# Running counts of tokens: comparing the tokens of a chunk with each other and looking up a table of sums over chunks, in place of triangular products of one-hot rows

### What is the reference?

```python
def step(carry, xs):
    att, cor = carry
    it, rt, vt = xs                       # the token, its result, whether the token is valid (0 <= q < 75)
    att = att.at[rows, it].add(vt.astype(jnp.int32))
    cor = cor.at[rows, it].add((rt * vt).astype(jnp.int32))
    return ((att, cor), (att[rows, it], cor[rows, it]))
...
attempts, correct, valid = _running_counts(q, r)
mastery = correct / jnp.maximum(attempts, 1.0)
s_enc = skill_f[..., None] * skill_w + skill_b
n_enc = attempts[..., None] * att_w + att_b
m_enc = mastery[..., None] * mast_w + mast_b
tup = jnp.concatenate([s_enc, n_enc, m_enc], axis=-1)
traj = jnp.einsum('bsc,ec->bse', tup, proj_w) + proj_b
...
h = tokenizer(...); h = h + scan_layer(layernorm(h)); h = h + experts(layernorm(h))
```

### What does the change do?

Each token of a chunk is compared with all tokens of its chunk (the token rows are spread over 128 partitions by a transfer), times a triangle: 32 blocks of 128x128, made on VectorE. Small products of these with four value columns (valid, and the result in three bf16 parts) give the counts within the chunk. A table (skill, chunk) of the sums over the chunks before comes from 30 products of the one-hot rows with the value columns; it is split into bf16 parts and looked up by products with a transposed one-hot, which GpSimd makes. The fp32 one-hot products, the totals and the picking are gone. The experts' sums move from `z` to `big`, are made after the features are split, in four pieces, and the first two quarters of experts are fetched during the segments 8 to 11, by SP alone.

```diff
-        wall = z[:].rearrange("p (x l j) -> p x l j", x=NX, l=NL)
...
-        oh = big[:, 0:1200].bitcast(BF16).rearrange("p (c b s) -> p c b s", c=CB, b=B)
-        ohq = big[:, 1200:3600].rearrange("p (c b s) -> p c b s", c=CB, b=B)
-        prod = big[:, 3600:8400].rearrange("p (w c b s) -> p w c b s", w=2, c=CB, b=B)
+        qrow = big[:, 0:T].bitcast(I32)
+        oh = big[:, 4096:5296].bitcast(BF16).rearrange("p (c b s) -> p c b s", c=CB, b=B)
+        eq = big[:, 5296:7344].bitcast(BF16).rearrange("p (c t) -> p c t", c=NC)
         f36n = big[0:FR, 8400:10448].bitcast(BF16)
+        oht = big[0:NSK, 13648:15696].bitcast(BF16)
+        vr = big[:, 12624:12688].bitcast(BF16).rearrange("p (c v) -> p c v", v=4)
+        pp = big[0:NSK, 12688:12768].bitcast(BF16).rearrange("p (b c v) -> p b c v", b=B, v=5)
+        rem = big[:, 12768:12864].rearrange("p (v c) -> p v c", v=3)
+        prs = big[0:NSK, 12864:12928].rearrange("p (v b c) -> p v b c", v=2, b=B)
+        wall = big[:, 19456:23552].rearrange("p (x l j) -> p x l j", x=NX, l=NL)
...
+        def expert(eng, q, p, g, loaded):
+
+            e = eng.value_load(slot[0:1, ds(q * GQ + g, 1)], min_val=0, max_val=NX)
+            eng.dma_start(we[:, p * GQ + g, :, :], wsum[ds(e, 1)].rearrange("o i l j -> i (o l) j")
+                          ).then_inc(loaded, 16)
+
         def experts(eng, q, p, half):
 
...
-            sp.dma_start(cf[:, 0:NSK], consts[:, 0:NSK]).then_inc(s_iota, 16)
+            sp.dma_start(cf[:, 0:NSK + 1], consts[:, 0:NSK + 1]).then_inc(s_iota, 16)
+            sp.dma_start(qrow[:, 0:L], tokrow[:, 0:L].partition_broadcast(128)).then_inc(s_row[0], 16)
             sp.dma_start(cbf[:], constb.bitcast(BF16)).then_inc(s_cb, 16)
-            sp.dma_start(cm[:], cmask.bitcast(BF16)).then_inc(s_cm, 16)
-            sp.dma_start(cf[:, NSK:CFW], consts[:, NSK:CFW]).then_inc(s_con, 16)
+            sp.dma_start(qrow[:, L:T], tokrow[:, L:T].partition_broadcast(128)).then_inc(s_row[1], 16)
+            sp.dma_start(cf[:, NSK + 1:CFW], consts[:, NSK + 1:CFW]).then_inc(s_con, 16)
...
-            sp.wait_ge(wall_summed, 1)
+            sp.wait_ge(wall_summed, 4)
             sp.dma_start(wsum[0:NX].rearrange("x i l j -> i x l j"), wall).then_inc(wsum_stored, 16)
             sp.dma_start(wsum[NX], si[:]).then_inc(wsum_stored, 16)
 
             sp.wait_ge(route_step, 5)
             sp.wait_ge(wsum_stored, 32)
-            for q in range(2):
-                experts(sp, q, q, 0)
...
+                    if NSEG // 2 <= s < NSEG // 2 + 2 * GQ // CB_:
+                        e = blk - NSEG // 2 * CB_
+                        expert(sp, e // GQ, e // GQ, e % GQ, we_first[e // GQ])
...
-            pool.wait_ge(s_cm, 16)
-            pool.tensor_copy(cmf[:], cm[:]).then_inc(cmf_ready, 1)
-            pool.wait_ge(s_con, 16)
+            pool.wait_ge(s_iota, 16)
+            for i in range(4):
+                pool.wait_ge(s_row[i // 2], 16)
+                cols = slice(i * T // 4, (i + 1) * T // 4)
+                pool.tensor_scalar(oht[:, cols], qrow[0:NSK, cols], con("iotap", NSK), None, ALU.is_equal
+                                   ).then_inc(onehot_t, 1)
+
+            pool.wait_ge(part_step, 9)
             pool.wait_ge(si_ready, 1)
             pool.wait_ge(s_wall, 16)
-            pool.tensor_tensor(wall, wall, si[:].unsqueeze(1).to_broadcast([HID, NX, NL, HID]), ALU.add
-                               ).then_inc(wall_summed, 1)
-
-            pool.wait_ge(route_step, 5)
-            pool.wait_ge(wsum_stored, 32)
-            for q in range(2):
-                experts(pool, q, q, 1)
...
+            pool.wait_ge(route_step, 5)
+            pool.wait_ge(wsum_stored, 32)
...
-            act.wait_ge(tot_ready, 1)
-            act.activation(tot[:], ps[0:CB, 0, 0:B * NSK], ACT.Copy).then_inc(tot_sb, 1)
-
+            act.wait_ge(s_cb, 16)
+            act.activation(ps[:, 5, 0:128], cbn("tri"), ACT.Copy).then_inc(tri_ready, 1)
             act.preload_act_table_set("natural_log_exp_and_others")
-            act.wait_ge(tot_ready, 2)
-            act.activation(totr[:], ps[0:CB, 0, 256:256 + B * NSK], ACT.Copy).then_inc(tot_sb, 1)
...
-                if w == 1:
-                    act.wait_ge(wsum_stored, 32)
...
+            dve.wait_ge(tok_f, 1)
+            dve.tensor_scalar(val[:, 0, :], tf[:, 0, :], 0.0, None, ALU.is_ge).then_inc(feat, 1)
+            dve.wait_ge(feat, 1)
+            dve.scalar_tensor_tensor(ft[:, 3, :], tf[:, 0, :], float(NSK), val[:, 0, :], ALU.is_lt, ALU.mult
+                                     ).then_inc(feat, 1)
+            dve.wait_ge(feat, 2)
+
+
+            dve.tensor_copy(vr[:, :, 3], ft[:, 3, :]).then_inc(values, 1)
+            dve.tensor_tensor(rem[:, 0, :], tf[:, 1, :], ft[:, 3, :], ALU.mult).then_inc(values, 1)
+            dve.wait_ge(values, 2)
+            dve.tensor_copy(vr[:, :, 2], rem[:, 0, :]).then_inc(values, 1)
+            dve.wait_ge(values, 3)
+            dve.tensor_tensor(rem[:, 1, :], rem[:, 0, :], vr[:, :, 2], ALU.subtract).then_inc(values, 1)
+            dve.wait_ge(values, 4)
+            dve.tensor_copy(vr[:, :, 1], rem[:, 1, :]).then_inc(values, 1)
+            dve.wait_ge(values, 5)
+            dve.tensor_tensor(vr[:, :, 0], rem[:, 1, :], vr[:, :, 1], ALU.subtract).then_inc(values, 1)
+
             dve.wait_ge(s_iota, 16)
-            dve.wait_ge(tok_f, 1)
             iot = con("iota").unsqueeze(1).unsqueeze(1).to_broadcast([128, CB, B, NSK])
             qv = cb_view(tf[:, 0, :]).unsqueeze(3).to_broadcast([128, CB, B, NSK])
-            rv = cb_view(tf[:, 1, :]).unsqueeze(3).to_broadcast([128, CB, B, NSK])
             dve.tensor_tensor(oh, iot, qv, ALU.is_equal).then_inc(onehot, 1)
-            dve.wait_ge(onehot, 1)
-            dve.tensor_tensor(ohq, oh, rv, ALU.mult).then_inc(onehot_r, 1)
-
-            def counts(w, i):
-
-                n = min(3, CB - 3 * i)
-                dve.wait_ge(cum_ready, 6 * w + i + 1)
-                dve.tensor_tensor(prod[:, w, 3 * i:3 * i + n].rearrange("p c b s -> p (c b s)"),
-                                  ps[:, 1 + i, 0:n * B * NSK],
-                                  oh[:, 3 * i:3 * i + n].rearrange("p c b s -> p (c b s)"), ALU.mult
-                                  ).then_inc(cum_used, 1)
-
-            for i in range(6):
-                counts(0, i)
+            dve.memset(pp, 0.0).then_inc(split, 1)
+
+
+            def same(c):
+
+                dve.scalar_tensor_tensor(eq[:, c, :], qrow[:, c * 128:(c + 1) * 128], tf[:, 0, c:c + 1],
+                                         ps[:, 5, 0:128], ALU.is_equal, ALU.mult).then_inc(equal, 1)
+
+            dve.wait_ge(tri_ready, 1)
+            dve.wait_ge(s_row[0], 16)
+            for c in range(CB):
+                same(c)
...
-            dve.wait_ge(cum_used, 6)
-            dve.tensor_reduce(cb_view(ft[:, 1, :]), prod[:, 0], AX.X, ALU.add).then_inc(feat, 1)
-            dve.tensor_scalar(val[:, 0, :], tf[:, 0, :], 0.0, None, ALU.is_ge).then_inc(feat, 1)
-            dve.wait_ge(feat, 2)
-            dve.scalar_tensor_tensor(ft[:, 3, :], tf[:, 0, :], float(NSK), val[:, 0, :], ALU.is_lt, ALU.mult
-                                     ).then_inc(feat, 1)
-            dve.wait_ge(feat, 3)
-            dve.tensor_tensor(ft[:, 0, :], tf[:, 0, :], ft[:, 3, :], ALU.mult).then_inc(feat, 1)
+
+            ahead = ps[0:NSK, 2, 0:4 * NC].rearrange("p (b c v) -> p b c v", b=B, v=4)[:, :, 1:CB]
+            ppc = pp[:, :, 1:CB]
+            dve.wait_ge(before, 1)
+            dve.wait_ge(split, 1)
+            dve.tensor_copy(ppc[:, :, :, 0], ahead[:, :, :, 3]).then_inc(split, 1)
+            dve.tensor_reduce(prs[:, 0, :, 1:CB], ahead[:, :, :, 0:3], AX.X, ALU.add).then_inc(split, 1)
+            dve.wait_ge(split, 2)
+            dve.tensor_tensor(ppc[:, :, :, 1], ahead[:, :, :, 3], ppc[:, :, :, 0], ALU.subtract).then_inc(split, 1)
+            dve.wait_ge(split, 3)
+            dve.tensor_copy(ppc[:, :, :, 2], prs[:, 0, :, 1:CB]).then_inc(split, 1)
+            dve.wait_ge(split, 5)
+            dve.tensor_tensor(prs[:, 1, :, 1:CB], prs[:, 0, :, 1:CB], ppc[:, :, :, 2], ALU.subtract
+                              ).then_inc(split, 1)
+            dve.wait_ge(split, 6)
+            dve.tensor_copy(ppc[:, :, :, 3], prs[:, 1, :, 1:CB]).then_inc(split, 1)
+            dve.wait_ge(split, 7)
+            dve.tensor_tensor(ppc[:, :, :, 4], prs[:, 1, :, 1:CB], ppc[:, :, :, 3], ALU.subtract).then_inc(split, 1)
 
             dve.wait_ge(set1_sb, 1)
             dve.tensor_tensor(wpair[:], w2[:, 0:NF].unsqueeze(2).to_broadcast([E, NF, NF]),
                               w2[:, 0:NF].unsqueeze(1).to_broadcast([E, NF, NF]), ALU.mult).then_inc(pair_ready, 1)
-            counts(1, 0)
-            counts(1, 1)
-            dve.tensor_scalar(val[:, 0, :], ft[:, 1, :], 1.0, None, ALU.max).then_inc(feat, 1)
-            dve.wait_ge(feat, 5)
-            dve.reciprocal(val[:, 1, :], val[:, 0, :]).then_inc(feat, 1)
```

(174 more changed lines are left out.)

### What did one profiled run look like?

The page is one execution under the profiler, slowest core; times in us unless marked ns, Lnnn a source line. Parts: engine busy times, 40 slices in busy tenths (PEclk is TensorE's granted clock), DMA queues, the critical chain, the costliest instruction groups (busy, mean ns, idle before and its releaser), DMA issues.

```text
span 547.1 us, 7219 instructions
## 1 busy us (share of the span) xinstructions
PE 498.0 (91%) x2404; PEld 253.5 (46%) x2404; DVE 429.0 (78%) x459; ACT 389.7 (71%) x712; POOL 348.9 (64%) x182
## 2 busy tenths in 40 slices
PE   4995896999999989999999999999899899999996
PEld 2563544444443544444354444445444343365555
DVE  6416846889999999999998999999999999523231
ACT  2000467879889798888879888897988987665751
POOL 2023022768797988888788887878989887521230
PEclk9955566899999999999999999999999999999999
DMA  8104064434445345454445545545454543033541
GB/s 227 34 0 163 17 188 187 159 140 165 163 177 214 153 164 220 153 212 173 160 158 171 216 158 164 212 168 180 177 184 176 208 192 116 0 94 92 163 141 52
DMA packets 23120, 83.30 MB, mean 152 GB/s; under 512 B 3613, under 2 KB 12958, under 8 KB 14894
## 3 DMA queue, kind: packets, MB, share of 16 engines
q1 hardware_dynamic: 20674, 78.42, 39.8%
q0 software_dynamic: 1536, 4.20, 3.0%
q10 hardware_dynamic: 876, 0.24, 0.2%
HBM read 79.05 MB, written 3.80 MB: 151 GB/s over the span
## 4 chain that ended last, share of the span: by engine, by line
PE 43%; ACT 27%; DVE 18%; issue 7%; POOL 2%; DMA 1%; POOLq 1%; SPq 0%; DVEq 0%
DVE big L870 12%; PE ps L1128 12%; ACT big L501 11%; ACT ps L518 9%; PE ps L1107 5%; PE ps L1197 4%; DVE bd L846 4%; PE ps L976 3%; PE ps L975 3%; PE ps L1088 3%; ACT dut L491 2%; PE ps L964 2%; ACT xe L478 1%; PE ps L1074 1%; PE ps L1019 1%
## 5 line engine op out<-in xcount | busy, mean ns | idle before, releaser
L418 POOL TENSOR_TENSOR big<-big 128x1024 f32<-128x1024 f32 x128 | 301.0, 2365 | 57.2 <-DVE big L870 54.9
L870 DVE TENSOR_TENSOR_SCAN big<-ps,carry,big 128x512 f32<-128x512 f32 x192 | 237.0, 1268 | 10.1 <-ACT ps L518 9.1
L1128 PE MATMUL ps<-big,cf 128*128 128x512 f32 x512 | 240.6, 603 | 1.2 <-POOL big L418 1.2
L518 ACT ACTIVATE ps<-dl,na 128x512 f32<-128x512 f32 x256 | 176.1, 694 | 24.4 <-DVE big L870 23.2
L501 ACT ACTIVATE big<-ps 128x512 f32<-128x512 f32 x252 | 135.2, 591 | 20.3 <-PE ps L1107 20.3
L1128 PEld LDWEIGHTS ps<-big,cf 128*128 128x128 f32 x512 | 91.7, 190 | 109.7 <-issue 99.8
L1107 PE MATMUL ps<-bd,dut 32*128 32x256 f32 x1024 | 76.2, 413 | 23.9 <-ACT big L501 21.7
L1107 PEld LDWEIGHTS ps<-bd,dut 32*128 32x128 f32 x1024 | 47.8, 190 | 74.5 <-ACT big L501 45.5
L870 DVE TENSOR_TENSOR_SCAN big<-ps,big 128x512 f32<-128x512 f32 x64 | 75.8, 1211 | 6.8 <-ACT ps L518 6.5
L314 POOL DMA_DIRECT2D wes<-wsum x32 | 17.4, 542 | 69.8 <-issue 67.7
L846 DVE TENSOR_TENSOR bd<-ps,cf 128x512 f32<-128x512 f32 x64 | 42.6, 668 | 4.8 <-PE ps L1107 2.8
(11 more groups left out here) (165 smaller groups left out, 396.8 us busy)
## 6 DMA issues: line engine op xcount, KB each, us to landing
big<-crow SPq DMA_DIRECT2D x64, 1024.0 KB, 4.7
wes<-wsum SPq DMA_DIRECT2D x32, 128.0 KB, 2.6
wes<-wsum POOLq DMA_DIRECT2D x32, 128.0 KB, 2.9
z<-wr SPq DMA_DIRECT2D x1, 2048.0 KB, 9.4
wsum<-z SPq DMA_DIRECT2D x1, 2048.0 KB, 7.7
h_t<-z SPq DMA_DIRECT2D x8, 128.0 KB, 2.7
crow<-cst SPq DMA_DIRECT2D x8, 64.0 KB, 4.6
cf<-consts SPq DMA_DIRECT2D x1, 467.0 KB, 5.5
```

The lines of the kernel that those rows point to most:

```text
L418: pool.tensor_tensor(pv[:, at % NPV], hb[:, s % 2, 2 * j:2 * j + 2, :], cr[:, blk % NCR, n:n + 2, :], ALU.mult).then_inc(p_done, 1)
L518: act.activation(ps[:, AB + st % NA, :], dl[:, s % 3, :], ACT.Exp, scale=na[:, k * N + n:k * N + n + 1]).then_inc(a_ready, 1)
L870: dve.tensor_tensor_scan(h, way(ps[:, AB + st % NA, :]), h, initial, ALU.mult, ALU.add).then_inc(scan_done, 1)
L1128: pe.matmul(ps[:, YB, :], con("cen128"), pv[:, at % NPV, w, :], start=False, stop=stop).then_inc(sum_done, 1)
```

### How fast was the old version?

| | us |
|---|---|
| median of 3 runs | 546.54 |
| lowest, highest | 545.12, 555.31 |
| the profiled execution, its own time | 548.82 |
| its span from the first to the last instruction | 547.1 |

### Faster or slower?

The edit saved 3.0% of the run time.

| | before | changed |
|---|---|---|
| median of 4 runs, us | 550.92 | 528.43 |
| lowest, highest, us | 545.12, 557.12 | 527.37, 532.55 |
| the profiled execution, us | 548.82 | 528.33 |
| its span, us | 547.1 | 526.7 |

The ratio of the times is 0.9695, with a 95% interval of 0.9605 to 0.9785: faster by 3.0%. Two of the four runs before (555.31 and 557.12 us) were in a slower state that some executions fall into, and the ratio leaves them out. Taken from 546.54 us, the time from which the forecast counted, it gives about 530 us.

The account below looks back on a forecast made before the run. TensorE was taken as the bound, busy without a gap from 17 to 49 us on mostly fp32 one-hot products. Ending L742's product some 23 us earlier gave 546.5 - 23 = 523.5 us, range 514 to 532.

Parts of the forecast that it names:

- The main cause: Ahead of the state-space part: fp32 one-hot products leave TensorE, so L742's product ends some 23 us earlier than 50.93 us.
- The terms of the new path: Up to L742's product, mostly on VectorE: items reaching 25.3 us plus about 3 of waits, ending near 28 us.
- Eight small steps at 0.2 us: On the new path, after tokens arrive and are cast at about 3.1 us: counted as 1.9 us.
- The comparisons: On the new path: thirty-two comparisons of 128x128 at about 0.33 us each, 10.6 us.
- GpSimd's one-hot: 4096 columns beside the new path: no more than 8.8 us, hidden behind VectorE.
- The step that failed: From L742's product to the kernel's end: what is saved ahead of it, some 23 us, should come off the end.
- I count nothing for it: GpSimd's 4096-column sum, after the features are split: with its 7.7 us store it ends just before first C rows are wanted.
- strongest rival: In the scans: TensorE, nearly idle early, keeps its low clock well into them, eating the 23 us; 552 us; slower: 0.02.

### Why the forecast had the direction and most of the size, and where its gain was too large

The forecast was 523.5 us (514 to 532), 4.2% under the time before; measured were 528.4 us and a ratio of 0.9695.

The main cause is as forecast: the fp32 triangular products left TensorE, on whose way all later stages hung. The product that ends the counting moved from 50.9 to 26.8 us (24.1 us; 23 were forecast), the first scan from 85.9 to 65.3, and the span fell from 547.1 to 526.7 us. With nothing but the second pass turned from fp32 to bf16, the kernel before took 533.7 us, ratio 0.9762; its span is 13.3 us shorter, two thirds of the change's 20.4. And over the two kernels and four variants of them, whose first scans start between 57 and 86 us, the time from there to the end is 460.7 to 461.4 us: the gain is made ahead of the first scan and nowhere else.

The terms of the new path were good as a sum: it should have ended near 28 us and ended at 26.8. Eight small steps at 0.2 us stood as 1.9 where they add up to 1.6, and took 1.6. The comparisons were sized at 10.6 us and took 8.4. GpSimd's one-hot was to take at most 8.8 us and hide behind VectorE; it took 11.3, and though nothing waited for it, three small steps of VectorE beside it took 1.18, 0.99 and 1.08 us. In a run without the experts' sum, where they met the one-hot's instructions at other moments, they took 0.25, 0.20 and 0.23, and the product that ends the counting came 1.1 us earlier.

The step that failed is that what is saved ahead of this product comes off the end, with "I count nothing for it" said of GpSimd's sum of the experts: 24.1 us were saved and 20.4 came off. The forecast asked whether the sum and its store end in time, and they do. It didn't ask what the sum does to VectorE while it runs. Put at 34.9 to 44.2 us, it lies on three VectorE steps that go from SBUF to SBUF: 2.35, 1.92 and 2.49 us, in place of 0.29, 0.25 and 0.28. They stand in front of the copies of the features that TensorE waits for, and the dt product (the first one that needs the last of these copies) started 1.9 us later than it would have (22.2 us ahead of the kernel before, not 24.1). The kernel before, and the same with the bf16 pass, run these steps unheld with TensorE at the same pace, and need 14.8 us from the first transposes of the features to the dt product; the changed kernel needs 16.7.

The rest of the gap in the profiled execution, 1.65 us, lies between the first dt product and the first scan: 15.92 us there, 14.27 in the kernel before, with the same instructions. The first burst of 16 products that feeds the scans took 2.09 us, 1.15 before. The forecast's strongest rival was a low clock of TensorE that reaches well into the scans, at 552 us, a price for which it gave no working. By the granted clock it didn't come: it was 0.987 on average in the changed kernel, 0.940 before, and the scans keep their 461 us. What came is a slow pace at a granted clock of 1.00 that lasted through the first burst, and against the kernel before it cost those 1.65 us.

So 24.1 - 1.9 - 1.65 gives 20.5 us, and the span is 20.4 shorter. The profiled execution before, 548.82 us, stood 2.3 above the median on which the forecast was set, so a part of its gain isn't in the medians.

With the experts' sum left out the three steps are back to their old times and the kernel takes 521.9 us, 6.6 less than the changed kernel. That this is close to the forecast is partly luck, for the hold is only a part of it. In the profiled executions the spans differ by 9.1 us: 1.1 from the earlier end of the counting, 5.2 between the transposes and the dt product, 2.1 from there to the first scan, 0.7 behind it. Of the 5.2 us, 1.9 are the hold at the slow pace, and 3.3 go with a quicker TensorE (eight transposes in 0.62 us in place of 1.04).

What the hold is: beside the sum, the time of the held step follows GpSimd's instruction and not its own work. A maximum over 32 columns, 0.16 us alone, took 8.50 us when the sum was one instruction of 8.80 us, and ended 0.04 us behind it. A cast of 0.34 us took 5.06 in the kernel with the bf16 pass and ended 0.22 us behind the sum. With the sum in 16 pieces of 0.72 us the longest of the three steps took 0.86. A shared bandwidth would have slowed them alike in either cut. Steps that read PSUM weren't held: a cast of the same size out of PSUM took 0.54 us beside the sum, as in the kernel before.

The Trainium skill, "SBUF — State Buffer", section "SBUF: two separate sides", calls the pair of ports that VectorE and GpSimd share "an exclusive lock, not a bandwidth split": whoever starts first has it for the whole instruction. The trace agrees for the sum: 8.50 us of hold beside an instruction of 8.80. Beside the one-hot it doesn't: of the three held steps one ended at 14.20 us and one at 17.06, while GpSimd's instructions of 2.83 us lasted until 15.88 and 18.70. The same section of the Trainium skill counts VectorE instructions with two SBUF inputs among those held by a GpSimd instruction that reads SBUF. Here one such step took 0.83 us in place of 0.48 beside the short pieces, but another, of 75x30 numbers, took 0.19 us beside the one-hot and wasn't held.

Left open: what sets TensorE's pace ahead of the first scan. The sum alone doesn't decide it: with the sum present in 16 pieces eight transposes took 0.62 us, as without it, and with the bf16 pass, where the sum was over 8 us before the transposes, they took 1.04. Open too is why the holds beside the one-hot are shorter than its instructions.

### What carries over to other kernels?

When a change takes one engine's work off the path, look at what now runs beside the new path: a long GpSimd instruction moved out of the way of one stage can hold short SBUF-to-SBUF steps of VectorE in the next, here up to as long as it lasted. Cutting it shortens each hold but lets more steps be held (9.2 us against 9.7 for the same stretch, 3.8 without the sum), so it wants a place where VectorE works out of PSUM or not at all: in the kernel before, the sum ran at 37.5 to 46.3 us beside three steps that read PSUM and one reduction, and held none. And before a new algorithm is built, price the old one in the narrower type: here that alone, with the results as coarse as bf16 keeps them, gave 13.3 of 20.4 us.

### What did the runs show of the hardware that was not expected?

TensorE's recorded granted clock and its pace are not the same thing. In the kernel before, the 32 transposes at 56.8 us ran at a granted clock of 0.50 (1.2 GHz) and took 3.60 us; in the changed kernel, at 32.7 us, they ran at 1.00 (2.4 GHz) and took 3.60 us as well, and the next eight took 1.04 us in both. With GpSimd's work in 16 pieces the same eight took 0.62 us, also at 1.00. The stretches of these products in the kernel before and in the one with 16 pieces (start:end, length, busy us of PE, PEld, DVE, ACT, POOL; granted clock, DMA share, GB/s):

```profile
57.00:72.00 15.00, 15.00 (x81) 8.10 (x80) 10.22 (x27) 8.46 (x16) 2.83 (x5) 0.50 0.26 67
...
36.00:42.00 6.00, 5.70 (x46) 2.74 (x43) 5.79 (x11) 6.00 (x12) 6.00 (x9) 1.00 0.00 0
```

TensorE had been idle for 9.18 us ahead of the 32 transposes in the changed kernel, and for 7.75 us in the kernel before.
